# Cross attention as (P ctx) Wv with tiled products, transposed context straight into x3, and 38 zero products at the start

## The chip, the cores and the metric

The kernel runs on the eight cores of one Trainium2 chip. Each core takes 128 of the 256 rows of one of four sequences and computes them alone; no data passes between cores. The time is device microseconds of the slowest core. The words used for the engines are the profile's: PE is TensorE (PEld its weight loads), DVE is VectorE, ACT is ScalarE, POOL is GpSimd and SP issues the DMAs. A matmul takes a stationary operand (the weight load) and streams the columns of the moving one.

## The reference, cut to what matters

A decoder layer on x of shape (4, 256, 128), with a context of shape (4, 1601, 64); all fp32.

```python
x = x + self_attention(layernorm(x))       # 8 heads of 16, causal, a rank-one term per head on the scores
x = x + cross_attention(layernorm(x), ctx)
x = x + experts(layernorm(x))              # 8 experts, top 2, and a shared one, 128 -> 512 -> 128, gelu

def cross_attention(query, ctx):           # one head of width 128
    q, k, v = query @ Wq + bq, ctx @ Wk + bk, ctx @ Wv + bv
    return softmax(q @ k.T) @ v
```

The 1601 keys make 13 tiles of 128 (the last has 65). The experts' result is divided by its largest absolute value per row before it is added.

## The kernel before

Everything is one straight program per engine, written by hand; an engine runs its list in order and waits on semaphores, so the order in the code is the order on the chip. There is no scheduler. The PSUM is used by banks of 512 columns.

*Start.* `busy` runs zero products on PE (line 360) while x is loaded: 10 and then 13. Then come the masks of four heads (line 367), the transposes of the rows' means (379), of the reciprocal deviations `rstd` (392), the products for q, k and v (398 to 406). q and k are scaled on DVE (lines 753, 758).

*Self-attention.* `score_head` (line 411) makes scores of four heads at once, each on its own 32 rows of the array. DVE takes maxima two heads at a time (762), ACT the exponentials (641). Each head's two tiles of probabilities are transposed by PE (`turn_head`, 441), copied to SBUF (DVE 768, ACT for the last two), and multiplied with v by `sum_heads` (453), whose outputs are four groups of 32 columns of the array. Zero products (416) stand between these steps. DVE then makes the reciprocal of the eight denominators (780), spreads it over 128 columns, does the means and centring of Wv and Wout (787 to 795) and the query's bias term (797, 798), and scales the sums to `oT` (801).

*Cross attention.* The scores are (x Wq Wk') ctx': `qx` is the query after both weights (502 to 510, 813, 814), and line 521 multiplies it with four runs of keys (512, 512, 384 and 193). The values are made ahead: `context_values` (486) computes ctx Wv for all 13 tiles of keys, with ones for the bias, in the gaps in which PE waits for the query. ACT copies them to SBUF as `vx`. The probabilities are transposed (531) and multiplied with `vx` (543), 129 columns wide: the first column carries the mean, so that x2 needs no further mean. The first two runs have maxima of their own and are rescaled at the end, on DVE (853, 857). x2 is then transposed (566) and copied to `x3cT` (861).

*Experts.* `up(e)` (577) makes four products, ACT applies gelu to each (711), `down(e)` (592) sums four products. The first expert's up products use the unscaled `x3cT`, and DVE multiplies the result by `rstd` (`pre`, 868); the rest use `x3T` (864). The gate product (603) stands after up(0); from it POOL and DVE compute the routing weights: z (874), a power on POOL (350), and a chain of small operations to `mix` (890). DVE accumulates `acc` from every expert's `down` bank (900, 904). There are three down banks, so `down(3)` waits until `acc` has taken bank 0 (`down_taken`).

## Time and profile before

| what | value |
|---|---|
| median of 3 runs | 53.08 us (52.9 to 53.33) |
| the profiled execution | 53.04 us |
| its span on the slowest core, core 3 | 51.2 us (the other cores 48.8 to 51.1) |
| PE busy | 44.7 us, 87% of the span |
| DVE, ACT, POOL busy | 28.1, 26.4, 5.8 us |
| DMA | 6.86 MB, busy until about 25 us, then idle |

The span runs from the first to the last instruction of one core; the execution's own time is 1.8 us longer. A page of the profile shows one core. Busy shares don't say what limits a stretch; the chain of waits does, followed back from the last instruction. Matmuls overlap in the records, so the pace of a series is read from its starts, not from the duration of one.

### The profile page before, as it was taken

Reading aid. Unit: us, or ns where it says so; the run is one execution under the profiler, and the core shown is the slowest. Engines: PE = TensorE matmul, PEld = TensorE weight load, DVE = VectorE, ACT = ScalarE, POOL = GpSimd, SP = SyncE. Lnnn points to the kernel's source line nnn. Section 1 sums busy time; section 2 is a strip of 40 time slices with the busy share of each in tenths; the row PEclk is TensorE's granted clock in tenths of the full one; section 3 lists DMA queues with packets and bytes.
Section 4 is the critical chain, followed back from the end, with each engine's and each line's share of the span. In section 5 each row is a group of like instructions: output and inputs, shape, how many; then the busy total and the mean of one; then the engine's idle time right before and its main releaser. Section 6 shows DMA issues by size and latency. Waiting matters only on the chain.

```text
span 51.2 us, 1043 instructions; the slowest of 8 cores (48.8 to 51.2 us)
## 1 busy us (share of the span) xinstructions
PE 44.7 (87%) x373; PEld 39.1 (76%) x373; DVE 28.1 (55%) x95; ACT 26.4 (52%) x86; POOL 5.8 (11%) x19
## 2 busy tenths in 40 slices
PE   2980999999999999999999957999999999999500
PEld 2960899857677689965799927999999999999400
DVE  0913534459769964317996833605889445227440
ACT  0902023049992525672996940299957755862000
POOL 4800550000000001200000004093000000000000
PEclk9999999999999999999999999999999999999999
DMA  0489999999998999999400000000000000000001
GB/s 0 81 272 156 266 263 225 338 317 327 307 346 317 368 355 317 336 279 223 155 25 13 6 0 0 0 6 0 0 0 0 0 13 0 0 0 0 0 0 51
DMA packets 1669, 6.86 MB, mean 134 GB/s; under 512 B 320, under 2 KB 960, under 8 KB 1280
## 3 DMA queue, kind: packets, MB, share of 16 engines
q1 hardware_dynamic: 1520, 6.60, 43.5%
q10 hardware_dynamic: 144, 0.20, 1.3%
q8 instruction: 3, 0.05, 0.4%
q14 instruction: 2, 0.02, 0.1%
HBM read 6.73 MB, written 0.07 MB: 133 GB/s over the span
## 4 chain that ended last, share of the span: by engine, by line
PE 82%; DMA 8%; DVE 3%; issue 1%; ACT 1%; DVEq 0%
PE scores L577 16%; PE upper L592 16%; DMA x_in<-x_pack 8%; PE scores L521 5%; PE scores L453 4%; PE scores L441 4%; PE scores L486 4%; PE scores L543 3%; PE upper L531 3%; PE upper L543 2%; PE scores L367 2%; PE upper L416 2%; PE upper L486 2%; PE upper L406 2%; PE upper L404 2%; PE scores L416 1%
## 5 line engine op out<-in xcount | busy, mean ns | idle before, releaser
L711 ACT ACTIVATE hid<-scores,ffn_in 128x128 f32<-128x128 f32 x32 | 8.9, 378 | 3.1 <-PE scores L577 3.1
L592 PE MATMUL upper<-expert_in,hid 128*128 128x128 f32 x72 | 9.2, 275 | 0.0
L592 PEld LDWEIGHTS upper<-expert_in,hid 128*128 128x128 f32 x72 | 8.6, 192 | 0.0
L577 PE MATMUL scores<-x3T,expert_in 128*128 128x128 f32 x64 | 8.4, 276 | 0.0
L577 PEld LDWEIGHTS scores<-x3T,expert_in 128*128 128x128 f32 x64 | 7.7, 192 | 0.0
L904 DVE SCALAR_TENSOR_TENSOR acc<-upper,mix,acc 128x128 f32<-128x128 f32 x8 | 2.8, 351 | 4.0 <-PE upper L592 3.9
L321 POOL TENSOR_TENSOR rstd<-var_eps,minus_half 128x1 f32<-128x1 f32 (+1 forms) x3 | 1.8, 606 | 26.0 <-ACT squares L620 22.8
L360 PE MATMUL upper<-zeros 128*128 128x128 bf16 x27 | 3.5, 313 | 1.0 <-DVE zeros L725 1.0
L360 PEld LDWEIGHTS upper<-zeros 128*128 128x128 bf16 x27 | 3.0, 148 | 1.1 <-DVE zeros L725 1.0
L818 DVE TENSOR_REDUCE run_nmax<-scores 128x1 f32<-128x512 f32 (+2 forms) x4 | 2.2, 572 | 1.5 <-PE scores L521 1.5
L521 PE MATMUL scores<-cT,qx 128*128 128x512 f32 (+2 forms) x8 | 2.9, 499 | 0.0
L486 PE MATMUL scores<-wv,cT 65*128 65x129 f32 x18 | 2.7, 275 | 0.0
L441 PE MATMUL scores<-ident,probs 128*128 128x128 f32 x16 | 2.7, 280 | 0.0
L900 DVE SCALAR_TENSOR_TENSOR acc<-down_b_in,mix,acc 128x128 f32<-128x128 f32 x7 | 2.5, 352 | 0.2
L768 DVE COPY probsT<-scores 128x512 f32<-128x512 f32 x3 | 2.1, 689 | 0.9 <-PE scores L441 0.9
L453 PE MATMUL scores<-probsT,v 128*32 128x128 f32 x32 | 2.5, 279 | 0.0
L486 PEld LDWEIGHTS scores<-wv,cT 65*128 65x128 f32 x18 | 2.4, 194 | 0.0
L521 PEld LDWEIGHTS scores<-cT,qx 128*128 128x128 f32 x8 | 1.4, 190 | 1.2 <-issue 1.0
L367 PE MATMUL scores<-masks,identb 128*128 128x256 bf16 x4 | 1.0, 409 | 1.4 <-ACT masks L615 1.4
L641 ACT ACTIVATE probs<-scores,nmax 128x256 f32<-128x256 f32 x4 | 1.9, 476 | 0.7 <-DVE nmax L762 0.7
L543 PE MATMUL scores<-vx,cprobsT 128*128 128x129 f32 x16 | 2.1, 274 | 0.0
L531 PE MATMUL upper<-ident,cprobs 128*128 128x128 f32 (+1 forms) x13 | 2.0, 279 | 0.0
(159 smaller groups left out, 78.7 us busy)
## 6 DMA issues: line engine op xcount, KB each, us to landing
expert_in<-expert_w SPq DMA_DIRECT2D x3, 1536.0 KB, 15.8
down_b_in<-down_b SPq DMA_DIRECT2D x1, 576.0 KB, 20.7
cT<-ctxT SPq DMA_DIRECT2D x1, 400.2 KB, 7.6
cross_in<-cross_pack SPq DMA_DIRECT2D x1, 384.0 KB, 6.3
key_in<-key_pack ACTq DMA_DIRECT2D x1, 192.5 KB, 4.1
qv_in<-qv_pack SPq DMA_DIRECT2D x1, 129.0 KB, 4.7
x_in<-x_pack SPq DMA_DIRECT2D x1, 128.5 KB, 3.8
xT_in<-xT SPq DMA_DIRECT2D x1, 128.0 KB, 3.8
```

The costliest lines, as they stand in the source:

```text
L360: mm(prod[:, 0:P], zeros[:], zeros[:], start=True, stop=True)
L441: last = tr(bank[:, at + t * P:at + (t + 1) * P], probs[:, ORDER[n], t * P:(t + 1) * P], ident[:])
L453: last = mm(heads_bank[rows, :], head_values(t, h), probsT[:, h, t * P:(t + 1) * P], start=(h % 2 == 0 and t == 0), stop=(h % 2 == 1 and t ...
L486: last = mm(vx_bank[group][0:m, at:at + V], cT[0:KD + 1, j * P:j * P + m], wv[:], start=True, stop=True)
L521: mm(run_scores(i), qx[:], cT[:, lo:hi], start=True, stop=True).then_inc(cscore_filled, 1)
L531: last = tr(bank[0:m, n * P:(n + 1) * P], cprobs[:, j * P:j * P + m], ident[:])
L543: product = mm(bank, cprobsT[0:m, j, :], vx[0:m, j, :], start=(j == first), stop=(j == last))
L577: last = mm(scores[:, at:at + P], up_in(e, i), x3T[:] if e else x3cT[:], start=True, stop=True)
L592: last = mm(bank, hid[:, e % 4, i, :], down_in(e, i), start=(i == 0), stop=(e < E and i == IT - 1))
L711: a.activation(hid[:, e % 4, i, :], scores[:, at:at + P] if e else pre[:, i, :], ACT.Gelu, bias=ff("up_b")[:, e * IT + i:e * IT + i + 1]). ...
L900: link(d.scalar_tensor_tensor(out=acc[:], in0=down_b_in[:, e, :], scalar=mix[:, e:e + 1], in1=so_far, op0=ALU.mult, op1=ALU.add))
L904: last = d.scalar_tensor_tensor(out=acc[:], in0=down_bank[e % 3][:, 0:C], scalar=mix[:, e:e + 1], in1=acc[:], op0=ALU.mult, op1=ALU.add)
```

## The change

Cross attention is reassociated: the probabilities are multiplied with the raw context (64 wide), and the result, transposed as it comes, is multiplied with Wv once. That takes away the 13 products of `context_values` and their copies, and adds the raw context as a second input.

- The context's tiles 0 to 6 lie on partitions 0 to 63 of `cT` and tiles 7 to 12 on 64 to 127. Scores of a low and a high run use 64 rows of the array each (`score_step`), sums of low and high tiles 64 columns each (`sum_keys`). There are three steps of keys instead of four runs, and the key bias gets products of its own (`bias_step`).
- The weights are centred by seven products with a matrix `centre` (made by POOL) and with the biases, placed after the first transposes of self-attention; `own_x` puts the centred x into the bank `x_bank`, in which x1 and x2 are accumulated by products. It runs twice, since the bank is started anew.
- Denominators are spread, transposed and inverted over 128 columns: `rdenT` and `crdenT` are reciprocals of 128 x 128. Rescaling factors and the four parts of the cross denominator are transposed by PE.
- `x3` comes transposed from `wv` and `context`; the transpose of x2 is gone.
- 38 zero products stand at the start instead of 23, the transposes of the means ahead of two of the masks.
- Three experts' up products use `x3cT` and go through `pre`; the gate product stands after the fourth `up`, and `down(2)` waits for z.
- DVE takes all four maxima of self-attention before its copies. The key pack loses a matrix and the cross pack two; the second bias input of the experts is loaded before their last third.

Names in the diff below are those of the changed kernel: `bank(n, lo, hi)` is a part of PSUM bank n, `zeros`, `ident` and `centre` are constants. The diff shows PE's list where it differs, and two places on DVE.

```diff
-WARM_START = 10
-WARM_MASKED = 13
...
+WARM_START = 38
 WARM_SCORES = 10
-WARM_TURNS = [5, 6, 4]
+WARM_TURNS = [4, 6, 4]
+WARM_CROSS = 4
+RAW = 3
...
+STEPS = [((0, 2), (7, 9)), ((2, 4), (9, 11)), ((4, 7), (11, KT))]
...
+            def own_x():
+                mm(x_bank[:, 0:V], xT_in[:, 0:P], centre[:], start=True, stop=False)
+                mm(x_bank[:, V:], ident[:], root_eps[:], start=False, stop=False)
...
-            fill(turned_bank[1], WARM_TURNS[0])
...
+            pe.wait_ge(probs_ready, 3)
+            pe.wait_ge(centre_ready, 1)
+            pe.wait_ge(cross_loaded, 16)
+            mm(wout_bank, cf("woutT"), centre[:], start=True, stop=True)
+            mm(w2_bank, cf("wqT"), cf("wkT_twice"), start=True, stop=True)
+            mm(wv_bank, cf("wvT_twice"), centre[:], start=True, stop=True)
+            pe.wait_ge(root_bk_ready, 1)
+            mm(small_bank[:, 0:1], cf("wkT_twice"), cf("bq"), start=True, stop=True)
+            mm(small_bank[:, 1:2], cf("wqT"), root_bk[:], start=True, stop=True)
+            mm(small_bank[:, 2:3], cf("bq").to_broadcast([P, P]), cf("bk"), start=True, stop=True)
+            mm(small_bank[:, 3:4], centre[:, 1:V], cf("bv"), start=True, stop=True).then_inc(weights_filled, 1)
+            busy(spare, WARM_TURNS[0])
             turn_two(1)
+            busy(spare, WARM_TURNS[1])
+            turn_two(2)
             sum_two(0)
-            fill(turned_bank[2], WARM_TURNS[1])
-            turn_two(2)
+            turn_head(6, last_bank[0]).then_inc(probs_turned, 1)
             sum_two(1)
-            for n in range(2):
-                turn_head(6 + n, last_bank[n], 0).then_inc(probs_turned, 1)
+            turn_head(7, last_bank[1]).then_inc(probs_turned, 1)
+            own_x()
+            pe.wait_ge(last_ready, 1)
+            sum_heads(ORDER[6:7])
+            pe.wait_ge(den_ready, 1)
+            tr(den_bank, den_wide[:], ident[:]).then_inc(den_turned, 1)
             sum_two(2)
-            fill(bank_of(upper, 3), WARM_TURNS[2])
-            pe.wait_ge(rden_ready, 1)
-            tr(rden_bank, rden_wide[:], ident[:]).then_inc(rden_turned, 1)
-            for n in range(2):
-                pe.wait_ge(last_ready, n + 1)
-                last = sum_heads(ORDER[6 + n:7 + n])
-            last.then_inc(sum_filled, 1)
-            def context_values(runs):
-                for j in (j for run in runs for j in range(*run)):
-                    group = next(n for n, (a, b) in enumerate(VALUES) if a <= j < b)
-                    m, at = tile_rows(j), (j - VALUES[group][0]) * V
-                    last = mm(vx_bank[group][0:m, at:at + V], cT[0:KD + 1, j * P:j * P + m], wv[:],
-                              start=True, stop=True)
-                    if j == VALUES[group][1] - 1:
-                        last.then_inc(vx_filled, 1)
-            pe.wait_ge(cT_loaded, 16)
-            pe.wait_ge(ones_ready, 1)
-            pe.wait_ge(wv_ready, 1)
-            pe.wait_ge(cross_loaded, 16)
-            mm(prod[:, 2 * P:3 * P], cf("wqT"), cf("wkT_bk"), start=True, stop=True
-               ).then_inc(w2_filled, 1)
-            context_values(WAITING["heads"])
+            pe.wait_ge(last_ready, 2)
+            sum_heads(ORDER[7:8]).then_inc(sum_filled, 1)
...
+            def bias_step(n, high):
+                half = slice(high * KD, (high + 1) * KD)
+                mm(step_scores(n, high), small[half, 0:1].to_broadcast([KD, P]), keys(n, high), start=True, stop=False)
+            def score_step(n, high):
+                half = slice(high * KD, (high + 1) * KD)
+                return mm(step_scores(n, high), qx[half, :], keys(n, high), start=False, stop=True)
...
+            for high in range(2):
+                bias_step(0, high)
...
+            mm(qx_bank, w2[:], x2cT[:], start=True, stop=True)
+            mm(c_bank, x2cT[:], small[:, 1:2], start=True, stop=True).then_inc(qx_filled, 1)
+            for high in range(2):
+                bias_step(1, high)
             pe.wait_ge(rstd_ready, 2)
-            tr(prod[:, 0:P], rstd[:, 1, 0:1].to_broadcast([P, P]), ident[:]).then_inc(rstd_turned, 1)
-            context_values(WAITING["query"])
+            turned_column(qx_rstd_bank, rstd[:, 1, 0:1]).then_inc(rstd_turned, 1)
+            pe.wait_ge(wv_ready, 1)
+            bias_step(EARLY, 0)
...
+            for n in range(EARLY):
+                score_step(n, 0)
+                score_step(n, 1).then_inc(cscore_filled, 1)
+            score_step(EARLY, 0).then_inc(cscore_filled, 1)
+            bias_step(EARLY, 1)
+            score_step(EARLY, 1).then_inc(cscore_filled, 1)
...
+            def sum_keys(to, places, more=False):
+                low = [i for i in places if ORDER_KEYS[i] < LOW]
+                high = [i for i in places if ORDER_KEYS[i] >= LOW]
+                for n in range(max(len(low), len(high))):
+                    for group, some in enumerate((low, high)):
+                        if n < len(some):
+                            m = tile_rows(ORDER_KEYS[some[n]])
+                            last = mm(to[group * KD:(group + 1) * KD, :], ctx_in[0:m, ORDER_KEYS[some[n]], :],
+                                      cprobsT[0:m, some[n], :], start=(n == 0), stop=(not more and n == len(some) - 1))
+                return last
...
+            mm(x_bank[:, 0:V], oT[:], wout[:], start=False, stop=False)
+            mm(x_bank[:, 0:V], cf("bv").to_broadcast([P, P]), centre[:], start=False, stop=False)
+            pe.wait_ge(c_query_ready, 1)
+            turn_keys(0)
+            busy(bank(4, 0, P), WARM_CROSS)
+            turn_keys(1)
+            pe.wait_ge(ctx_loaded, 16)
+            pe.wait_ge(cprobsT_ready[0], 1)
+            sum_keys(early_bank[0], range(*TURNS[0][0:2])).then_inc(early_filled, 1)
+            turn_keys(2)
+            pe.wait_ge(rescale_ready, 1)
+            for n in range(EARLY):
+                last = turned_column(rescale_bank[:, n * P:(n + 1) * P], rescale[:, n:n + 1])
+            last.then_inc(rescale_turned, 1)
+            pe.wait_ge(cprobsT_ready[1], 1)
+            sum_keys(early_bank[1], range(*TURNS[1][0:2])).then_inc(early_filled, 1)
+            turn_keys(3)
+            pe.wait_ge(early_den_ready, 1)
+            parts = [early_den[:, 0:1], early_den[:, 1:2], cden[:, 2:3], cden[:, 3:4]]
+            for n, part in enumerate(parts):
+                last = mm(cden_bank, part.to_broadcast([P, P]), ident[:], start=(n == 0), stop=(n == 3))
+            last.then_inc(cden_turned, 1)
+            pe.wait_ge(cprobsT_ready[2], 1)
+            pe.wait_ge(cprobsT_ready[3], 1)
+            sum_keys(context_bank, range(TURNS[2][0], KT), more=True)
+            for n in range(EARLY):
+                pe.wait_ge(early_sum_ready, n + 1)
+                last = mm(context_bank, ident[:], early_sum[:, n, :], start=False, stop=(n == EARLY - 1))
+            last.then_inc(context_filled, 1)
+            pe.wait_ge(context_ready, 1)
+            mm(x3_bank, wv[:, 1:V], context[:], start=True, stop=True).then_inc(x3_filled, 1)
+            mm(x_bank[:, 0:V], context[:], wv[:], start=False, stop=True).then_inc(x2_filled, 1)
...
+            up(1)
+            pe.wait_ge(rstd_ready, 3)
+            turned_column(x3_rstd_bank, rstd[:, 2, 0:1]).then_inc(rstd_turned, 1)
+            up(2)
+            up(3)
...
+            dve.wait_ge(den_turned, 1)
+            link(d.reciprocal(rdenT[:], den_bank))
             dve.wait_ge(sum_filled, 1)
             d.tensor_tensor(oT[:], heads_bank, rdenT[:], ALU.mult).then_inc(oT_ready, 1)
...
+            for e in range(RAW):
+                dve.wait_ge(up_filled, e + 1)
+                d.tensor_tensor(pre[:, e], bank(e).rearrange("p (i t) -> p i t", i=IT),
+                                rstdT[:, 0:P].unsqueeze(1).to_broadcast([P, IT, P]), ALU.mult
+                                ).then_inc(pre_ready, 1)
```

The order of instructions shows it at three places. The first is PE in self-attention, from the ten zero products behind the last scores: before, then after (`banks` is any bank, `cross_in` the pack of cross-attention weights).

```order
L416 MATMUL upper<-zeros 128x128 x10
L441 MATMUL scores<-ident,probs 128x128 x4
L416 MATMUL scores<-zeros 128x128 x5
L441 MATMUL scores<-ident,probs 128x128 x4
L453 MATMUL scores<-probsT,v 32x128 x4
L416 MATMUL scores<-zeros 128x128 x6
L441 MATMUL scores<-ident,probs 128x128 x4
L453 MATMUL scores<-probsT,v 32x128 x4
L441 MATMUL scores<-ident,probs 128x128 x4
L453 MATMUL scores<-probsT,v 32x128 x4
```

```order
L381 MATMUL banks<-zeros 128x128 x10
L458 MATMUL banks<-ident,probs 128x128 x4
L489 MATMUL banks<-centre,cross_in 128x129
L490 MATMUL banks<-cross_in 128x128
L491 MATMUL banks<-centre,cross_in 128x129
L493 MATMUL banks<-cross_in 128x1
L494 MATMUL banks<-root_bk,cross_in 128x1
L495 MATMUL banks<-cross_in 128x1
L496 MATMUL banks<-cross_in,centre 128x1
L381 MATMUL banks<-zeros 128x118 x4
L458 MATMUL banks<-ident,probs 128x128 x4
L381 MATMUL banks<-zeros 128x118 x6
```

Transposes and sums alternated with zeros; now nine rows of weight products and zeros stand between the first and second transposes, and the sums come behind all of these rows.

The second is PE from the first transposes of cross-attention probabilities to the last sums; before, then after.

```order
L531 MATMUL upper<-ident,cprobs 128x128 x4
L486 MATMUL upper<-wv,cT 128x129
L531 MATMUL upper<-ident,cprobs 128x128 x4
L543 MATMUL scores<-vx,cprobsT 128x129 x4
L531 MATMUL upper<-ident,cprobs 128x128 x4
L531 MATMUL upper<-ident,cprobs 65x128
L543 MATMUL scores<-vx,cprobsT 128x129 x4
L543 MATMUL upper<-vx,cprobsT 128x129 x5
L566 MATMUL upper<-ident,x 128x128
```

```order
L557 MATMUL banks<-ident,cprobs 128x128 x4
L381 MATMUL banks<-zeros 128x128 x4
L557 MATMUL banks<-ident,cprobs 128x128 x4
L568 MATMUL banks<-cprobsT,ctx_in 64x128 x4
L557 MATMUL banks<-ident,cprobs 128x128 x3
L386 MATMUL banks<-ident,rescale 128x128 x2
L568 MATMUL banks<-cprobsT,ctx_in 64x128 x4
L557 MATMUL banks<-ident,cprobs 128x128
L557 MATMUL banks<-ident,cprobs 65x128
L596 MATMUL banks<-ident,early_den 128x128 x2
L596 MATMUL banks<-ident,cden 128x128 x2
L568 MATMUL banks<-cprobsT,ctx_in 64x128 x5
```

Whole products of 129 columns became half-array products of 128, with more transposes and four products for the denominator between them.

The third is PE from the first up product on; before, then after.

```order
L577 MATMUL scores<-x3cT,expert_in 128x128
L582 MATMUL upper<-ident,rstd 128x128
L577 MATMUL scores<-x3cT,expert_in 128x128 x3
L603 MATMUL upper<-ffn_in,x3T 128x8
L577 MATMUL scores<-x3T,expert_in 128x128 x8
L592 MATMUL upper<-expert_in,hid 128x128 x4
```

```order
L620 MATMUL banks<-x3cT,expert_in 128x128 x8
L386 MATMUL banks<-ident,rstd 128x128
L620 MATMUL banks<-x3cT,expert_in 128x128 x4
L620 MATMUL banks<-x3T,expert_in 128x128 x4
L648 MATMUL banks<-ffn_in,x3T 128x8
L633 MATMUL banks<-expert_in,hid 128x128 x8
```

The gate product (128x8) moved from behind the fourth up product to behind the sixteenth.

## Rows read from the trace of the kernel before

**Rows 1.** Span and mean granted clock, cores 1 and 3.
```profile
core 1: 48.8 us, clock 1.000
...
core 3: 51.2 us, clock 0.999
```

**Rows 2.** The page's part 4: the chain that ended last, shares by engine.
```profile
PE 82%; DMA 8%; DVE 3%; issue 1%; ACT 1%; DVEq 0%
```

**Rows 3.** Timeline of core 3: start us, us, engine, what, [idle before].
```profile
0.99 2.63 PE L360 MATMUL upper<-zeros 128*128 128x128 bf16 x23 [0.99 <-DVE zeros L725]
...
4.61 0.49 DVE L732 BATCH_NORM_STATS2 bn<-x_in 128x6 f32<-128x128 f32 x2 [1.76 <-DMA x_in<-x_pack]
...
8.11 1.06 PE L404 MATMUL upper<-xcT,wkg 128*128 128x128 f32 x4
...
9.96 0.78 PE L411 MATMUL scores<-k,q 32*128 32x256 f32 x8
```

**Rows 4.** The same of core 1.
```profile
3.79 0.49 DVE L732 BATCH_NORM_STATS2 bn<-x_in 128x6 f32<-128x128 f32 x2 [0.94 <-DMA x_in<-x_pack]
...
7.71 0.71 PE L411 MATMUL scores<-k,q 32*128 32x256 f32 x8 [0.17 <-DVE k L758]
```

**Rows 5.** Timeline of core 3 in self-attention, by engine.
```profile
11.21 0.71 PE L411 MATMUL upper<-k,q 32*128 32x256 f32 x8
...
11.86 0.73 PE L416 MATMUL upper<-zeros 128*128 128x128 bf16 x10
...
17.26 0.28 PE L475 MATMUL upper<-ident,rden_wide 128*128 128x128 f32 x1
...
17.46 0.64 PE L453 MATMUL scores<-probsT,v 128*32 128x128 f32 x8
...
18.03 0.49 PE L496 MATMUL upper<-cross_in 128*128 128x128 f32 x2
...
18.28 0.29 DVE L798 TENSOR_REDUCE b<-bq_wk 128x1 f32<-128x128 f32 x1
...
18.48 0.28 DVE L801 TENSOR_TENSOR oT<-scores,rdenT 128x128 f32<-128x128 f32 x1
...
11.51 0.48 ACT L641 ACTIVATE probs<-scores,nmax 128x256 f32<-128x256 f32 x1 [0.75 <-DVE nmax L762]
...
15.21 0.20 ACT L641 ACTIVATION_READ_ACCUMULATOR probs<-upper,nmax 128x1 f32 x1
```

**Rows 6.** The chain in order of time: start us, us, what.
```profile
12.59 0.44 PE scores L441 x4
...
22.33 2.69 PE scores L521 x8
...
30.64 0.30 DVE x3cT L861
...
32.34 0.24 PE upper L603 x2
...
44.29 0.89 PE scores L577 x8
...
48.83 0.35 DVE y L918
```

**Rows 7.** Groups by form: shapes, count, busy us, mean ns.
```profile
L780 DVE RECIPROCAL rden<-den 128x8 f32<-128x8 f32 x1 | 0.2, 193 | 0.0
```

**Rows 8.** Timeline of core 3 in the experts.
```profile
32.44 0.69 DVE L868 TENSOR_TENSOR pre<-scores,rstdT 128x512 f32<-128x512 f32 x1 [0.38 <-ACT rstdT L697]
...
33.05 0.16 DVE L874 TENSOR_TENSOR z<-upper,ffn_in 128x8 f32<-128x8 f32 x1
...
33.23 1.28 ACT L711 ACTIVATE hid<-pre,ffn_in 128x128 f32<-128x128 f32 x4 [0.85 <-DVE pre L868]
...
37.92 0.35 DVE L904 SCALAR_TENSOR_TENSOR acc<-upper,mix,acc 128x128 f32<-128x128 f32 x1
...
39.66 1.06 PE L592 MATMUL upper<-expert_in,hid 128*128 128x128 f32 x8
```

569 lines of the change are left out of this document (252 added, 317 removed).

## Prediction

> **What bounds the kernel now.** I read the list of cores first, then the chain of waits, then each engine in order of time. On the slowest core, core 3, the chain lies on TensorE for 82% of the span [rows 1, 2]. The reader should see four stretches. *Start*: x lands at 4.61, but the first attention scores are issued only at 9.96. The first 23 zero products take 2.63 us, about 0.107 us for 128 columns, which is TensorE at 1.2 GHz, and the four instructions of the keys' product still go at 0.21 us each, twice the later pace [rows 3]. The granted clock is 1.0 throughout, so only the pace shows this level. Core 1 sees x at 3.79 and issues scores at 7.71, so it needs 3.92 us where core 3 needs 5.35 [rows 3, 4]. It was already at 2.4 GHz there, and its span is 48.8 us against 51.2. *Attention*, from 9.96 to the scaled sum oT at 18.48, is 8.52 us, and its last owner is VectorE: the sums by head are issued from 17.46, but VectorE is still reducing the query bias (line 798) until oT [rows 5]. *Cross attention* has two parts: oT to the last score at 22.33 + 2.69 = 25.02 (6.54 us), and on to x3cT at 30.64 + 0.29 = 30.93 (5.91 us) [rows 5, 6]. *Experts*, 30.93 to the end of y at 49.18, are 18.25 us, nearly all TensorE at its pace.
>
> **Prices.** A whole fp32 product of 128 columns is two instructions: 0.89 / 4 = 0.223 us. One with 8 columns costs 0.24, so a product with a single column is as dear as one with 128. A transpose is 0.11, a zero product 0.056 once the clock is up [rows 5, 6]. In tiled products, the four heads' column tiles stream 0.44 us in all, but the next whole product starts 0.57 after they start, and they start 0.20 after the 0.11 us transpose before them. So going into tiles and coming out costs about 0.1 us each way, plus the weight load that nothing hides: 0.03 for 32 columns, 0.107 for 128 [rows 5]. The Trainium skill (TensorEngine Tiling (Array Packing), Key Properties) says that a change of tiling mode drains TensorE and that tiles run independently; its table gives up to 2x for a dimension of 64. The trace agrees on the drain, with the 0.1 us above. By the table alone, with no such boundaries, the sum below would be some 1.9 us lower.
>
> **The start** (38 zero products in place of 23, and the transposes of the means ahead of two of the four masks). 38 at 0.107 end at 0.99 + 4.07 = 5.06, just where the masks begin, so the pause of 1.4 us goes. Core 3 rose only after 5 us of real work behind that pause; core 1, where x came 0.8 us earlier and the pause was shorter, had its scores out in 3.92 us [rows 3, 4]. Without a pause I expect every core up between about 4 and 7. Then 4.61 + 3.92 = 8.53 is the best, 9.3 for a core that rises near 7; the slowest core decides, and I take 9.05. **-0.9 us**, bounds -1.4 and -0.4. The smaller key pack and VectorE's dropped memset lie beside this wait and give nothing.
>
> **Attention.** In time from the first scores: ScalarE's first exponential starts at 1.55 (11.51) and the eighth is out at 15.41, 5.45; VectorE's copies between its maxima cost some of these 3.9 us, and I take 3.7, so 5.2 [rows 5]. But TensorE's own list grows. The ten zeros end at 2.4, four transposes at 2.85; then seven new weight products (three of 129 or 128 columns, four of one column, 0.223 each) 1.6, four zeros 0.2, four transposes 0.44, six zeros 0.33, four transposes 0.44: 6.0. Then come two pairs of sums with two transposes behind each (0.67 + 0.22 twice) 7.8, own_x 0.45, the sums of one head alone 0.67, the transposed denominator 0.11, and the last sums (0.57): filled at 9.8 with the pipeline's tail. The eighth exponential has been out for over 2 us by then, so no engine hides these products. VectorE's reciprocal is now 128 wide. Its nearest row is 0.193 us for 8 columns, against 0.16 for a plain operation of that width (z), so about 0.0046 us a column and 0.75 us in all; it starts at 9.3 and ends at 10.05. oT at 10.1 instead of 8.52: **+1.6 us**. Bounds: 9.85 if the reciprocal is like a plain operation (0.29) and 10.6 if every column costs twice my slope [rows 5, 7, 8]. The Trainium skill (VectorE: DVE Perf Modes, First, the fixed hardware budget) has the reciprocal repeat its divide step 8 times; at the 0.96 GHz of its Specifications that is an estimated 1.2 us, and oT would be at 10.6. VectorE loses the means, centring and query bias that made oT late; TensorE is late in its place. ScalarE's three copies of weights end before oT.
>
> **oT to the last score.** The products of x1 and x2cT end 1.05 after oT starts, x2cT at 1.38. Bias products of step 0 run before it is ready and are free; the query product and the one-column c product go to 2.17, bias of step 1 (row tiles, 0.43 and two boundaries) to 2.8, the transpose of rstd to 3.2, qx at 3.53. Scores: each half of the array streams 256 + 256 + 384 columns, 1.5 us, beside the other half, after the bias of the third step (0.64, from 3.24). Last score at 5.57 instead of 6.54: **-1.0 us**, bounds -0.5 and -1.3. The price per column of a 64-row tile isn't in the trace; the four 32-row tiles in one block streamed 256 columns of fp32 in 0.43 us, the pace of a whole product, and I use that (0.64 in the row with its 0.107 load and 0.1 drain) [rows 5].
>
> **Last score to x3cT.** All in order on TensorE, counted from the end of the score stream: four products into the x bank 0.9 and the boundary 0.2 (1.1), transposes 0.44, zeros 0.22, transposes 0.44 (2.2), wait for VectorE's copy to 2.55, tiled sums 0.43, boundary, five transposes (3.65), boundary, sums 0.43, boundary, two transposes (4.6), four denominator products 0.89 (5.5), boundary, sums 0.65, boundary, two identity products 0.45 (6.95), tail, context 0.29 (7.45), product 0.54, x3cT 0.35: 8.4, or 8.2 after the last score lands, instead of 5.91. **+2.3 us**. The direct x3 saves the transpose at the end but costs a product; the tiled sums save 13 x 0.223 - 1.5 = 1.4, and eleven new products and three boundary pairs eat more than that. Bounds: +1.3 with free boundaries, +2.9 with boundaries twice as dear. ctx adds 0.4 MB to the transfers (13 x 64 columns), ahead of the experts; the last experts are wanted only 9 us into the expert stretch, so I take nothing for it. The second reciprocal is free, it ends before the context is filled.
>
> **Experts.** TensorE's work is the same, but the gate product moves from behind the first expert to behind the fourth, and three `pre` products of 0.69, each overlapping the next by 0.08 as pre and z do, stand ahead of z on VectorE. z came 33.05 - 30.93 = 2.12 after x3cT. Now: 8 products with the start 1.95, transpose with its tail 0.3, x3T 0.35, rstdT 0.3 (short operations of VectorE and ScalarE take 0.28 to 0.35, as oT and y do), three pre 1.9: 4.8. The first release of a down bank came at 38.27, 7.34 after x3cT, and now comes 2.7 later, at 10.0. The fourth down product was issued at 39.66, 8.7 after x3cT, and is due at the same 8.7 to 8.9 now; so it waits about 1.2 us, and nothing later wins that back [rows 6, 8]. **+1.25 us**, bounds +0.9 and +1.6. The pace of ScalarE's gelu from SBUF (0.30 us apart against TensorE's 0.223) costs 0.5 us inside that wait.
>
> **Sum.** -0.9 + 1.6 - 1.0 + 2.3 + 1.25 = +3.25. The profiled run took 53.04 (span 51.2 and 1.8 around it), 0.04 under the median: 53.04 + 3.25 = **56.3 us**.
>
> **Rivals.** *Slower still* (0.15): boundaries of 64-wide tiles cost twice, or the long reciprocal, or the clock falls back in the cross stage, where transposes and waits alternate: about 57.6. *The gate is covered* (0.12): the routing chain is quicker or the bank free earlier; only the last term goes, 55.0. *TensorE isn't what ends last* (faster, 0.08): tiles slip beside whole products and the extra products into waits, so that attention ends with ScalarE. Then the sums are filled soon after the eighth exponential: 5.2 + transposes, copy and sums 1.4 = 6.6, oT at 7.0 (-1.5), and after the last score the last exponential, transposes, copy, sums, context and x3 make 4.8 (-1.2): 53.04 - 0.9 - 1.5 - 1.0 - 1.2 + 1.25 = 49.7. It decides once about half of the 6.6 us between the two accounts is hidden. For it speaks that the weight products need nothing late; against it that TensorE takes products in order and is already the chain's owner. *The change balances out* (0.05): half of that, near 53. That a clock gain alone turns the sign is excluded: it is worth at most 1.4 us.
>
> **How the numbers follow.** Forecast 0.60, the rivals as given. The bounds of the terms, not all at their ends together, make 55.0 to 57.4; the slower rival stretches it to 57.6, and the covered gate with its own spread to 54.4. One per cent, 0.5 us, is about what can be told from no change. Faster 0.08, within 0.05, slower 0.87.
>
> **What would show it.** Scores issued 8.5 to 9.3 us into the slowest core; TensorE without a pause from the ten zeros to the head sums; a reciprocal of 0.6 to 1.2 us just before oT; oT about 10 us after the first scores; 8 us between the last cross score and x3cT; an idle TensorE of about 1.2 us before the fourth down product. I am wrong if TensorE idles through attention, if tiled sums start without a gap, or if z comes under 4 us after x3cT.

## The result, and the profile after

The changed kernel took **56.57 us** (median of 4 runs, 56.39 to 56.7) against 53.08 us: 1.065 times the time before (95% interval 1.060 to 1.071), inside the forecast range and 0.3 us above the forecast. The profiled execution took 56.70 us, with a span of 54.8 us on core 6. (One of the six executions of the run called e10 below had a granted clock of 0.85 to 0.93 on cores 4 to 7 and took 56.09 us; it is left out of the comparisons.) Here is its page, part 1, then part 4 (shares of the chain by engine), then one DMA issue of part 6 (KB, us to landing).

```profile
PE 47.9 (87%) x420; PEld 41.5 (76%) x420; DVE 25.8 (47%) x73; ACT 25.2 (46%) x86; POOL 7.8 (14%) x28
...
PE 66%; DVE 13%; issue 10%; POOLq 3%; ACT 1%; POOL 1%; DVEq 0%
...
ctx_in<-ctx SPq DMA_DIRECT2D x1, 416.0 KB, 7.5
```

TensorE works 3.2 us more, VectorE 2.3 us less. That the chain's share of PE falls from 82% [rows 2] to 66% doesn't mean that TensorE matters less: about 10 us of the chain now run through rstd, a 4 us row called "issue", and the router on POOL and DVE. In the second half of that row VectorE is still scaling the first experts' products and making z (35.94 to 37.89, shown below), for which GpSimd waits. That is the new bound in the experts. The added ctx transfer lands 7.5 us after its issue at 3.04, long before the context sums at 26.9.

The chain in order of time on core 6 (start us, us, what), with the rows that cut it into the prediction's five stretches and those inside them that the text uses:

```profile
0.98 4.24 PE banks L381 x38
5.21 0.43 PE banks L393 x2
...
8.82 0.71 PE banks L434 x8
...
11.83 0.49 PE banks L489 x2
...
17.74 0.27 PE banks L510
18.03 0.97 DVE rdenT L805
19.03 0.30 DVE oT L807
...
23.94 0.49 PE banks L528 x3
24.47 0.49 PE banks L479 x2
...
25.63 0.45 PE banks L557 x4
...
26.94 0.66 PE banks L568 x8
...
28.30 0.59 PE banks L568 x8
...
31.69 0.30 DVE context L840
32.04 0.49 PE banks L607 x2
...
33.88 4.06 issue
37.94 1.70 POOLq L83
...
42.69 0.36 DVE acc L888
43.09 1.16 PE banks L633 x8
...
52.37 0.35 DVE y L902
```

Against [rows 3, 5, 6], in us (x3cT ends at 32.92, y at 52.72):

| stretch | before | after | difference | forecast |
|---|---|---|---|---|
| start to first scores | 9.96 | 8.82 | -1.14 | -0.9 |
| to oT | 8.52 | 10.21 | +1.69 | +1.6 |
| to the end of the last cross score | 6.54 | 5.40 | -1.14 | -1.0 |
| to the end of x3cT | 5.91 | 8.49 | +2.58 | +2.3 |
| to the end of y | 18.25 | 19.80 | +1.55 | +1.25 |
| sum | | | +3.54 | +3.25 |

Every term has the forecast's sign and lies within its bounds. The rest of the profile tells which of the reasons hold. First the timeline of core 6 at the start (start us, us, engine, what, [idle before]):

```profile
3.81 0.31 ACT L659 ACTIVATE masks<-x_in 128x128 bf16<-128x128 f32 x1 [1.38 <-DMA x_in<-x_pack]
...
5.00 0.64 PE L393 MATMUL banks<-masks,identb 128*128 128x256 bf16 x2
5.43 0.63 PE L386 MATMUL banks<-ident,mean_var 128*128 128x128 f32 x2
```

and of core 3, whose copy of the masks starts at 4.24:

```profile
5.00 0.50 PE L393 MATMUL banks<-masks,identb 128*128 128x256 bf16 x2
5.34 0.38 PE L386 MATMUL banks<-ident,mean_var 128*128 128x128 f32 x2
...
8.13 0.71 PE L434 MATMUL banks<-k,q 32*128 32x256 f32 x8
```

Two readings. Two transposes in 0.63 us are the pace of 1.2 GHz, in 0.38 that of 2.4: core 3 had risen by 5.3 us, core 6 only by 6.7, where four zero products take 0.23 us, though both ran the same zeros without a pause; the granted clock column reads 0.99 to 1.0 for all cores. And the masks' input was ready at 4.12 on core 6 and at 4.55 on core 3, but both begin at 5.00, when the last of the 38 zeros has gone through. The path at the start now begins with the zeros, not with x.

The experts on core 6, as in [rows 8]:

```profile
35.94 1.89 DVE L852 TENSOR_TENSOR pre<-banks,rstdT 128x512 f32<-128x512 f32 x3 [0.34 <-ACT rstdT L659]
...
37.18 2.53 PE L633 MATMUL banks<-expert_in,hid 128*128 128x128 f32 x16
37.74 0.15 DVE L858 TENSOR_TENSOR z<-banks,ffn_in 128x8 f32<-128x8 f32 x1
...
39.55 1.06 PE L620 MATMUL banks<-x3T,expert_in 128*128 128x128 f32 x8
...
41.34 1.06 PE L620 MATMUL banks<-x3T,expert_in 128*128 128x128 f32 x8
...
43.09 1.16 PE L633 MATMUL banks<-expert_in,hid 128*128 128x128 f32 x8 [0.70 <-DVE acc L888]
```

z comes 4.82 us after x3cT (2.12 before), and the fourth down product waits 0.70 us for the first release of a down bank at 43.04, 10.12 after x3cT. The first two down products last 2.37 us from start to start (37.18 to 39.55) where the pace is 1.79, so 0.58 is lost there: they follow gelu, whose twelve tiles from `pre` come 0.30 us apart. The fourth starts at 43.09 instead of 42.23 (41.34 and eight instructions at the pace, 0.89), so 0.86 from start to start is lost at the wait that the profile puts at 0.70. Together 1.44 us.

### The profile page after: what moved, and what is told of

Its sections match the earlier page's. It is cut to its first block, busy times and chain, and to the rows that moved or that the text cites. A ratio compares the mean times of both kernels' runs of the same rounds, so it can differ in the third digit from the quotient of the medians.

```text
span 54.8 us, 1128 instructions; the slowest of 8 cores (53.7 to 54.8 us)
## 1 busy us (share of the span) xinstructions
PE 47.9 (87%) x420; PEld 41.5 (76%) x420; DVE 25.8 (47%) x73; ACT 25.2 (46%) x86; POOL 7.8 (14%) x28
## 4 chain that ended last, share of the span: by engine, by line
PE 66%; DVE 13%; issue 10%; POOLq 3%; ACT 1%; POOL 1%; DVEq 0%
PE banks L381 10%; PE banks L633 10%; PE banks L620 5%; PE banks L524 4%; PE banks L458 4%; PE banks L568 4%; POOLq L83 3%; PE banks L469 3%; PE banks L393 3%; PE banks L434 2%; PE banks L528 2%; PE banks L557 2%; PE banks L386 2%; DVE rdenT L805 2%; PE banks L596 2%
## 5 line engine op out<-in xcount | busy, mean ns | idle before, releaser
L633 PE MATMUL banks<-expert_in,hid 128*128 128x128 f32 x72 | 9.7, 284 | 0.8 <-DVE acc L888 0.7
L633 PEld LDWEIGHTS banks<-expert_in,hid 128*128 128x128 f32 x72 | 9.0, 191 | 1.1 <-DVE acc L888 0.9
L748 ACT ACTIVATE hid<-banks,ffn_in 128x128 f32<-128x128 f32 x24 | 6.7, 365 | 3.0 <-PE banks L620 2.9
L381 PE MATMUL banks<-zeros 128*128 128x128 bf16 (+1 forms) x66 | 6.6, 273 | 1.0 <-DVE zeros L762 1.0
L381 PEld LDWEIGHTS banks<-zeros 128*128 128x128 bf16 x66 | 5.9, 129 | 1.4 <-DVE zeros L762 1.0
L620 PE MATMUL banks<-x3T,expert_in 128*128 128x128 f32 x48 | 6.3, 275 | 0.0
L620 PEld LDWEIGHTS banks<-x3T,expert_in 128*128 128x128 f32 x48 | 5.8, 192 | 0.0
L684 ACT ACTIVATE probs<-banks,nmax 128x256 f32<-128x256 f32 x8 | 3.7, 483 | 0.9 <-DVE nmax L796 0.9
L748 ACT ACTIVATE hid<-pre,ffn_in 128x128 f32<-128x128 f32 x12 | 3.6, 388 | 0.8 <-DVE pre L852 0.8
L620 PE MATMUL banks<-x3cT,expert_in 128*128 128x128 f32 x24 | 3.0, 278 | 0.3 <-DVE x3cT L843 0.3
```

The costliest lines, as they stand in the source:

```text
L381: last = mm(to, zeros[:], zeros[:, 0:to.shape[1]], start=True, stop=True)
L620: last = mm(bank(e % 4, i * P, (i + 1) * P), up_in(e, i), x3T[:] if e >= RAW else x3cT[:], start=True, stop=True)
L633: last = mm(to, hid[:, e % 4, i, :], down_in(e, i), start=(i == 0), stop=(e < E and i == IT - 1))
L684: a.activation(probs[:, h, :], score(h), ACT.Exp, bias=nmax[:, n:n + 1], accum_out=den1[:, h:h + 1]).then_inc(probs_ready, 1)
L748: a.activation(hid[:, e % 4, i, :], pre[:, e, i, :] if e < RAW else bank(e % 4, i * P, (i + 1) * P), ACT.Gelu, bias=ff("up_b")[:, e * IT + ...
```

## Experiments

The runs are called e1 to e13, without a fifth. The medians stand beside the kernel before run on the same chip (53.03 to 53.2 us). Differences are against the 56.57 us of the changed kernel unless it is said otherwise.

### The gate's place

```diff
-RAW = 3
+RAW = 1
...
             up(0)
-            up(1)
             pe.wait_ge(rstd_ready, 3)
             turned_column(x3_rstd_bank, rstd[:, 2, 0:1]).then_inc(rstd_turned, 1)
-            up(2)
-            up(3)
+            pe.wait_ge(x3T_ready, 1)
             mm(gate_bank, x3T[:], ff("gate_w"), start=True, stop=True).then_inc(gate_filled, 1)
+            up(1)
...
-                if 4 <= e + 2 < EX:
+                if e + 2 < EX:
                     up(e + 2)
```

> The changed kernel with one thing put back: the gate product stands behind the first expert's up products again (and only that expert's pre-activations are scaled on VectorE, from the second on x3T is the operand), all else as changed. Theory (TensorE idles 0.70 us and its down products stretch because the routing chain starts at z, 4.8 us after x3cT, where it started at 2.1 in the kernel before): z comes 2.5 to 3.0 us after x3cT, TensorE does not idle ahead of the fourth down product, and 1.0 to 1.5 us of the 1.55 that the experts lost come back: 55.1 to 55.6 us. Rival (the experts lost their time to gelu reading its input from SBUF and to the bank order, the routing chain only happens to end there): under 0.4 us comes back, 56.2 or more, and down(3) still waits.

Measured (e1): 55.65 us, 1.047 (1.039 to 1.054), so 0.9 us came back; x3cT to y is 18.90 us instead of 19.80. z comes 2.74 us after x3cT and no down product waits. But TensorE waits for x3T ahead of the gate, and the first down product stands behind two experts (core 1):

```profile
34.46 0.27 PE L386 MATMUL banks<-ident,rstd 128*128 128x128 f32 x1
34.85 0.29 DVE L846 SCALAR_TENSOR_TENSOR x3T<-x3cT,banks 128x128 f32<-128x128 f32 x1 [1.50 <-PE banks L386]
...
35.28 0.36 PE L646 MATMUL banks<-ffn_in,x3T 128*128 128x8 f32 x2 [0.55 <-DVE x3T L846]
```

The mechanism is the theory's, its size just under the stated 1.0. A further run put the gate behind the second expert (RAW = 2):

> The changed kernel with the gate product behind the second expert's up products (behind the fourth in the changed kernel, behind the first in e1_gate_early, which won 0.9 us but left TensorE idle 0.55 us for x3T and had two ups ahead of the first down product). Two experts are scaled on VectorE, z between them. Theory (the routing chain is covered as soon as z comes before about 3.5 us after x3cT, and the rest that e1 did not bring back is TensorE's wait for x3T): no idle ahead of the gate product, z at 2.6 to 2.9 us after x3cT, 54.7 to 55.2 us. Rival (e1 won all there is, what remains is the longer path of squares, rstd and x3T itself): 55.5 us or more.

Measured (e11): 55.25 us, 1.042 (1.034 to 1.049). z comes 2.74 us after x3cT as in the run before, the gate product waits for nothing, and x3cT to y is 18.57 us. So 1.23 of the 1.55 us are the late routing chain. The 0.32 that stay against the 18.25 before lie in the first down product, which lasts 1.20 us from start to start instead of 0.89 (core 6):

```profile
36.39 1.36 PE L633 MATMUL banks<-expert_in,hid 128*128 128x128 f32 x8
...
37.59 1.06 PE L620 MATMUL banks<-x3T,expert_in 128*128 128x128 f32 x8
```

The time is 0.05 us above the theory's range and 0.25 under the rival's.

### The start

```diff
-WARM_START = 10
+WARM_START = 25
```

(13 more follow it in the kernel before, so 38 instead of 23.)

> The kernel before with 38 zero products ahead of the masks instead of 23, nothing else. Theory (the pause of TensorE ahead of the masks held the clock at its lower level): TensorE is at the faster pace when the keys' product runs on every core, and the first scores come 0.5 to 0.9 us earlier on the slowest core: 52.2 to 52.6 us. Rival (the 38 cold products, 4.1 us of them, themselves end after x has landed and hold the masks back, so that nothing is won, or the clock rises no earlier): 53.0 or more.

Measured (e2): 51.85 us (51.73 to 52.06), 0.976 (0.971 to 0.981). This edit alone makes the kernel before 1.3 us faster, more than either account had (the theory's range began at 52.2): the slowest core has its scores out at 9.02 instead of 9.96, and the cores end within 1.3 us of each other instead of 2.4. From the masks to the first scores no core needs more than 4.00 us, where six cores of the kernel before, with pauses of 0.77 to 1.44 us ahead of the masks, needed 4.42 to 4.90. With 17 in that line (30 in all):

> The kernel before with 30 zero products ahead of the masks (23 in it, 38 in the changed one), nothing else. At 0.107 us they end at 4.2 us. Theory (what the zeros buy is the early clock, and it needs TensorE busy up to the masks; on cores where x lands early, 38 cold zeros end a microsecond after x and hold the masks back): the pause is at most 0.8 us, cores with early x gain up to 0.8, cores with late x may lose the early clock again: 51.4 to 52.3 us, and the pace of the keys' product on each core follows the length of its pause. Rival (only the count matters, each zero less costs): between 52.3 and 53.0, the first scores at 9.4 or later on the slowest core.

Measured (e9): 52.22 us, but in two groups: four executions from 51.64 to 51.85 and four from 52.59 to 53.12, a spread of 1.5 us where the version with 38 has 0.33. In each of the four longer ones, one or two cores take 50.8 to 51.2 us and all others 50.0 or less, with a granted clock of at least 0.99 everywhere. The slowest is the profiled one, and shows what such a core does. Core 5 in it, where x came late:

```profile
0.99 3.38 PE L360 MATMUL upper<-zeros 128*128 128x128 bf16 x30 [0.99 <-DVE zeros L725]
...
5.12 1.01 PE L367 MATMUL scores<-masks,identb 128*128 128x256 bf16 x4 [0.76 <-ACT masks L615]
...
8.17 1.06 PE L404 MATMUL upper<-xcT,wkg 128*128 128x128 f32 x4
...
10.01 0.82 PE L411 MATMUL scores<-k,q 32*128 32x256 f32 x8
```

and core 4 in the same execution:

```profile
4.33 0.60 PE L367 MATMUL scores<-masks,identb 128*128 128x256 bf16 x4 [0.24 <-ACT masks L615]
...
7.71 0.71 PE L411 MATMUL scores<-k,q 32*128 32x256 f32 x8
```

and core 1:

```profile
5.05 0.60 PE L367 MATMUL scores<-masks,identb 128*128 128x256 bf16 x4 [0.88 <-ACT masks L615]
...
8.43 0.71 PE L411 MATMUL scores<-k,q 32*128 32x256 f32 x8
```

Core 5 is [rows 3] over again: a pause of 0.76 us, the keys' product at 0.21 us an instruction, scores 4.89 us after the masks. Core 4 paused 0.24 us and needs 3.38. The theory let the length of the pause decide on each core, and that did not hold: core 1 paused 0.88 us and core 3 0.53, and both need 3.38, while cores 0, 2 and 7, whose masks waited for nothing, need 4.02 to 4.39. On cores 1 and 4 the pace had risen before the pause (their 30 zeros last 3.17 and 3.11 us instead of 3.38). What the runs show is this: with TensorE busy up to the masks no core was as late as core 5, with a pause some were, and the slowest of eight cores decides the time. How long the pause is depends on where x lands on each core, which the kernel does not set.

### Zeros between the transposes

```diff
-WARM_TURNS = [4, 6, 4]
-WARM_CROSS = 4
+WARM_TURNS = [0, 0, 0]
+WARM_CROSS = 0
```

> The changed kernel without the fourteen zero products that stand between the transposes of self-attention (4 and 6) and of cross attention (4); the 38 at the start and the 10 behind the scores stay. Theory (TensorE's list in order is the path in both stretches, so every zero costs its 0.056 us): oT comes 0.5 us earlier and x3cT 0.2 more, 55.8 to 56.0 us in all. Rival (the zeros fill waits for ScalarE's exponentials and keep the clock at its upper level): no gain or a slower pace of the products behind, 56.5 or more.

Measured (e3): 56.15 us (56.04 to 56.22), 1.057 (1.052 to 1.063), slower than the theory's 55.8 to 56.0. It gained 0.4 us, and x3cT starts at 32.10 instead of 32.57. The pace behind them stays at 0.223 us a product. On core 4 oT starts 9.70 us after the first scores instead of 10.21, so the ten zeros of self-attention (0.56 us) lie on the path almost whole. The four of cross attention won nothing: the last score to x3cT takes 8.49 us with and without them.

### What makes oT late

Head sums in one tiled block behind all transposes, by fours, and the transposed denominator ahead of them:

```diff
             turn_two(2)
-            sum_two(0)
             turn_head(6, last_bank[0]).then_inc(probs_turned, 1)
-            sum_two(1)
             turn_head(7, last_bank[1]).then_inc(probs_turned, 1)
             own_x()
-            pe.wait_ge(last_ready, 1)
-            sum_heads(ORDER[6:7])
             pe.wait_ge(den_ready, 1)
+            pe.wait_ge(probsT_ready[0], 1)
             tr(den_bank, den_wide[:], ident[:]).then_inc(den_turned, 1)
-            sum_two(2)
+            pe.wait_ge(probsT_ready[1], 1)
+            sum_heads(ORDER[0:4])
+            pe.wait_ge(probsT_ready[2], 1)
             pe.wait_ge(last_ready, 2)
-            sum_heads(ORDER[7:8]).then_inc(sum_filled, 1)
+            sum_heads(ORDER[4:8]).then_inc(sum_filled, 1)
```

> The changed kernel with self-attention's head sums gathered in one block at the end: all transposes first, then the heads 0, 2, 4, 6 and 1, 3, 5, 7 by fours, so that all four column tiles work at once and TensorE goes into tiles once instead of four times; the denominator is transposed ahead of the block. The same products. Theory (TensorE's own list, with four trips into tiles whose blocks use two tiles of four or one, is what makes oT late, and the reciprocal hangs on the transposed denominator): the block streams 0.9 us, the reciprocal runs beside it, and oT starts 8.1 to 8.5 us after the first scores instead of 10.2: 54.5 to 55.0 us. Rival (ScalarE's exponentials and the copies of the transposes end last anyway): oT moves by under 0.7 us, 56.0 or more.

Measured (e6): 54.53 us, 1.027 (1.020 to 1.034): 2.0 us. oT starts 8.26 us after the first scores. Core 5:

```profile
15.54 0.31 PE L507 MATMUL banks<-ident,den_wide 128*128 128x128 f32 x1
...
15.78 1.08 PE L469 MATMUL banks<-probsT,v 128*32 128x128 f32 x32
...
15.89 0.96 DVE L804 RECIPROCAL rdenT<-banks 128x128 f32<-128x128 f32 x1 [0.26 <-PE banks L507]
...
17.00 0.29 DVE L806 TENSOR_TENSOR oT<-banks,rdenT 128x128 f32<-128x128 f32 x1 [0.15 <-PE banks L469]
```

All 32 instructions of the sums stream in 0.9 us, where four blocks of 0.45 stood before: 0.9 us saved. Three trips into tiles fewer, at some 0.23 each (0.1 in, 0.1 out, 0.03 for a load), make 0.7. The reciprocal runs beside the block instead of behind it, 0.4. This division is an estimate from the rows, no run parts the three; together they make the 2.0 us. None of it was needed by the reassociation; it is the order of TensorE's list.

```diff
             mm(wout_bank, cf("woutT"), centre[:], start=True, stop=True)
-            mm(w2_bank, cf("wqT"), cf("wkT_twice"), start=True, stop=True)
-            mm(wv_bank, cf("wvT_twice"), centre[:], start=True, stop=True)
...
             sum_heads(ORDER[7:8]).then_inc(sum_filled, 1)
+            mm(small_bank[:, 0:1], cf("wkT_twice"), cf("bq"), start=True, stop=True)
...
+            mm(wv_bank, cf("wvT_twice"), centre[:], start=True, stop=True).then_inc(weights_filled, 1)
```

> The changed kernel with six of the seven weight products (query times key weights, value weights, the four of one column; all but the centred output weights) moved from between the transposes of self-attention to behind the head sums, where TensorE waits for the reciprocal and oT. Nothing left out. Theory (they lie on the path because TensorE works in order and no engine hides it, the one-column ones as dear as the others): the sums are filled 1.3 us earlier; the six then stand ahead of x1 and give back what is not covered by the wait of 0.9 us, so x1 is issued 0.6 to 0.95 us earlier: 55.6 to 56.0 us. Rival (ScalarE's exponentials end last and the products were hidden): x1 comes 0.4 us later instead, 56.9 or more.

Measured (e4): 55.85 us (five executions from 55.76 to 56.01, one at 56.63), 1.054 (1.048 to 1.060), 0.7 us less. On core 1 oT starts 8.94 us after the first scores instead of 10.21, so all six products (1.34 us) left that path. 0.5 us of it is lost at x1: oT ends at 18.00, but the six products stand ahead of x1, which starts at 18.64 (after 0.14 us in the changed kernel). x3cT is 0.85 us earlier.

```profile
18.64 0.39 PE L520 MATMUL banks<-wout,oT 128*128 128x129 f32 x2
```

The exponentials did not hide them.

### Two tiles or one

```diff
-                low = [i for i in places if ORDER_KEYS[i] < LOW]
-                high = [i for i in places if ORDER_KEYS[i] >= LOW]
+                low = list(places)
+                high = []
...
-            mm(x3_bank, wv[:, 1:V], context[:], start=True, stop=True).then_inc(x3_filled, 1)
+            mm(x3_bank, wv[0:KD, 1:V], context[0:KD, :], start=True, stop=True).then_inc(x3_filled, 1)
```

> The changed kernel with all thirteen context sums in one column tile of 64 instead of two side by side (the lower 64 rows of the context alone; the two products with the value weights then read 64 rows). The result is the same sum. Theory (two column tiles do stream beside each other at the pace of one whole product each, and the sums are on TensorE's path): each of the three blocks grows by two products of 0.223, 1.1 to 1.35 us in all, 57.7 to 57.9 us. Rival (two tiles share something, weight loads or the write side, so that side by side gains little; or the wait for the copies covers the difference): at most 0.4 us, 57.0 or less.

Measured (e7): 57.68 us, 1.085 (1.080 to 1.091), 1.1 us more. The three blocks last 1.06, 1.09 and 1.31 us where they last 0.66, 0.66 and 0.87. Six products more in line (1.34 us) became 1.27 us. So two column tiles of 64 stream beside each other at full pace. The Trainium skill (TensorEngine Tiling (Array Packing), Key Properties) says that tiles run independently; the trace agrees with these numbers.

### The end of cross attention

The four products into `x_bank` behind the context sums, one transpose instead of four denominator products (GpSimd's additions are left out of the diff):

```diff
-            own_x()
-            mm(x_bank[:, 0:V], oT[:], wout[:], start=False, stop=False)
-            mm(x_bank[:, 0:V], cf("bv").to_broadcast([P, P]), centre[:], start=False, stop=False)
             pe.wait_ge(c_query_ready, 1)
             turn_keys(0)
...
-            for n, part in enumerate(parts):
-                last = mm(cden_bank, part.to_broadcast([P, P]), ident[:], start=(n == 0), stop=(n == 3))
-            last.then_inc(cden_turned, 1)
+            turned_column(cden_bank, early_den[:, 0:1]).then_inc(cden_turned, 1)
...
             last.then_inc(context_filled, 1)
+            own_x()
```

> The changed kernel with two edits in the end of cross attention. The four products into the x bank (centred x, its constant, x1's and the value bias) move from behind the last score to behind the context sums, where TensorE waits 0.64 us for the context; and GpSimd adds the four denominator parts, so that one transpose of 0.11 us takes the place of four products of 0.223. Theory (TensorE's list in order owns the 8.4 us between last score and x3cT): 0.9 and 0.78 us leave the list, 0.3 comes back at the context, and part is lost to VectorE's copies that then end last: 0.7 to 1.1 us, 55.5 to 55.9 us. Rival (exponentials and copies own the stretch and the products stand in waits): under 0.3 us, 56.3 or more.

Measured (e8): 56.27 us, 1.057 (1.051 to 1.063), 0.3 us less. **The theory fell here**: 1.7 us of products left the list between the last score and the context, and x3cT came 0.29 us earlier. The trace (core 1) says where the rest went:

```profile
25.21 0.63 PE L561 MATMUL banks<-ident,cprobs 128*128 128x128 f32 x4 [0.63 <-ACT cprobs L705]
...
29.64 0.84 PE L572 MATMUL banks<-cprobsT,ctx_in 128*64 128x128 f32 x10 [0.51 <-ACT cprobsT L660]
...
31.85 0.39 PE L608 MATMUL banks<-context,wv 128*128 128x128 f32 x2
```

The first transposes start only 0.26 us earlier than at 25.47, as they now wait 0.63 for the first exponential; the last block waits 0.51 for ScalarE's copies; and behind the context the four products overran their wait by 0.3. TensorE owned this stretch, but its followers stood a few tenths behind. So the next version changed the order between the blocks: all transposes, then all sums in one block, the division on one column, two of the four x products in front and two in the wait for the context. The diff is against the changed kernel and shows TensorE's order alone, without the x products and the four denominator products, which move as said.

```diff
             turn_keys(0)
-            busy(bank(4, 0, P), WARM_CROSS)
             turn_keys(1)
-            pe.wait_ge(cprobsT_ready[0], 1)
-            sum_keys(early_bank[0], range(*TURNS[0][0:2])).then_inc(early_filled, 1)
             turn_keys(2)
...
-            sum_keys(early_bank[1], range(*TURNS[1][0:2])).then_inc(early_filled, 1)
             turn_keys(3)
+            sum_keys(early_bank[0], range(*TURNS[0][0:2])).then_inc(early_filled, 1)
+            pe.wait_ge(cprobsT_ready[1], 1)
+            sum_keys(early_bank[1], range(*TURNS[1][0:2])).then_inc(early_filled, 1)
...
             sum_keys(context_bank, range(TURNS[2][0], KT), more=True)
+            turned_column(cden_bank, early_den[:, 0:1]).then_inc(cden_turned, 1)
```

> The changed kernel with the end of cross attention in another order, the same sums. All four groups of transposes first, then the three groups of context sums in one tiled block; GpSimd adds the denominator parts and VectorE divides on one column, so that one transpose and a copy on ScalarE replace four products and the 128 wide reciprocal; the centred x stays behind the last score, x1 and the value bias go into the wait for the context. Theory (TensorE's order and its trips into tiles own the stretch, but e8_fewer_in_line showed the exponentials only 0.3 us behind it at its start and the copies 0.5 at its end, so products must leave from between the blocks, not only from its start): the block starts at about 3.1 us after the last score and streams 1.6 us, the context is filled at 5.7, x3cT at 7.0 to 7.3 instead of 8.4: 55.0 to 55.5 us. Rival (exponentials, copies and the rescaling own the stretch now, whatever TensorE's order): 0.3 to 0.6 us as in e8, 55.9 or more.

Measured (e12): 55.04 us, 1.040 (1.033 to 1.047), 1.5 us less; last score to x3cT takes 7.0 us instead of 8.5. It is 1.2 us less than e8; no run has the new order alone, without the narrow division and without the zeros left out. All 13 context products (26 instructions) are one row now, on core 1:

```profile
27.50 1.80 PE L573 MATMUL banks<-cprobsT,ctx_in 128*64 128x128 f32 x26
```

### Together

> The changed kernel with all that the runs so far point to, everything computed: head sums in one block by fours with the denominator transposed ahead of it (e6, 2.0 us), no zero products between transposes (e3, 0.4), the value weights' product behind the head sums, the cross end of e12 and the gate place of e11. Theory (the losses lie one after the other in different stretches and add up; what the change itself wins, the early clock and the shorter way to the cross scores, stays): 56.6 - 2.0 - 0.7 - 1.3 - 1.6 = 51.0, 50.6 to 51.5 us, and so faster than the kernel before and than the kernel before with 38 zeros (51.85). Rival (ScalarE's exponentials and the copies become the bound in both attentions, as they did in e8): 51.9 us or more.

Measured (e10): **51.33 us** (51.19 to 51.36), 0.969 of the kernel before (0.963 to 0.974). Its stretches on core 1 are 8.87, 7.53, 5.4, 7.0 and 18.59 us: against before -1.1, -1.0, -1.1, +1.1 and +0.3, together -1.8, and the profiled execution took 51.19, 1.85 under 53.04. So the reassociated kernel still pays 1.1 us at the end of cross attention, but has the early clock, the shorter way to the scores and a faster self-attention. The early clock does not come from the reassociation: the kernel before has it too with 38 zeros, and against that one (e2) e10 is ahead by 0.4 us by the ratios, 0.5 by the medians. Whether the kernel before would gain as much from an order of its own like e6's was not run, so that the reassociation itself pays is not shown.

> The kernel of e10_best with 34 zero products at the start instead of 38, nothing else. In it, and in the changed kernel, the masks start at 5.00 us on every core whose zeros all ran at 0.107 us, though their own inputs were ready 0.4 to 1.3 us earlier (masks' copy at 3.38 to 4.29 us, 0.31 long): the zeros now set the start. Theory (four zeros less let the slowest core begin 0.43 us earlier, and the pause that opens is at most 0.2 us, too short to cost the early clock): 50.8 to 51.1 us. Rival (with 34, as with the 30 of e9, the clock rises later on some core in some executions, and the slowest of eight decides): 51.3 us or more, with a wider spread than e10's 51.19 to 51.36.

Measured (e13): **50.96 us** (50.90 to 51.14), 0.964 (0.960 to 0.968). The masks start at 4.58 instead of 5.00 on the slowest core, the first scores at 8.62 instead of 8.87. The spread is 0.24 us, against 0.17 for e10, and nothing like the 1.5 of e9. This is the fastest version; it takes 10% less than the changed kernel, and 0.6 us (by the ratios) to 0.9 us (by the medians) less than the kernel before with 38 zeros.

## Why the prediction held, step by step

- **Start**: forecast -0.9, measured -1.14. That filling the pause brings the clock up earlier is shown by e2; e9 shows a core that is late after a pause, and also that the pause's length does not decide alone. The working was wrong in one point: it let the path begin where x lands and put the best case at 4.61 + 3.92. The path began at 5.00 at the last zero on every core that had not risen by then; that core 6 had x 0.8 us earlier than core 3 before brought nothing. From the masks on it is 3.8 us against 4.9. The text had seen that 38 zeros end "just where the masks begin", and took this for free; e13 prices it at 0.25 us by the first scores, 0.4 by the median. A later start and a shorter way offset each other, so the number is nearer than its working.
- **Attention**: +1.6, measured +1.69. The eighth exponential was out at 5.24 (forecast 5.2), TensorE was busy without a pause, and the products that the change adds are on the path (e4). The terms up to the third group of transposes add to 5.86, where the text has 6.0; it was 6.16 (14.98 on core 6). The reciprocal of 128 columns took 0.96 us, not the 0.75 of the slope; the 1.2 us worked out from the Trainium skill (VectorE: DVE Perf Modes, First, the fixed hardware budget) was too much by about as much as 0.75 was too little.
- **oT to the last score**: -1.0, measured -1.14. That 64-row tiles stream beside each other at the pace of whole products was an assumption; for column tiles e7 shows it. For the row tiles the trace of core 6 does: eight instructions of 256 columns stand in a row of 1.25 us, where one after the other at the pace of a whole product they would take 1.78.

```profile
22.65 1.25 PE L528 MATMUL banks<-cT,qx 64*128 64x256 f32 x8
```

- **Last score to x3cT**: +2.3, measured +2.58. The account by TensorE's list gave the right length, since TensorE was the owner by a few tenths. What it implied, that each product removed is worth its 0.223 us, is wrong (e8: 0.3 of 1.7). The 0.3 us that the sum missed arise early in it. Counted from the last score, and with the text's places less its 0.2, the first block of sums starts at 2.51 (forecast 2.35) and the five transposes behind it end at 3.87 (28.30 on core 6; forecast 3.45); from there on the difference stays at 0.4 and ends at 0.3.
- **Experts**: +1.25, measured +1.55. z at 4.8 (forecast 4.8), first release at 10.12 (forecast 10.0). The idle time of TensorE was 0.70 and not the 1.2 us forecast, since 0.58 is lost at the first two down products, which the text had put inside that wait at 0.5. The fourth down product came 10.17 after x3cT instead of 8.73, 1.44 later. So the term was mis-sized by 0.2 us at that product and by 0.1 behind it, where the next up product starts 1.00 us later instead of 0.89. e11 gives back 1.23, as the mechanism has it.
- **Rivals**: that the gate is covered fell with the 0.70 us wait; that TensorE is not what ends last fell with e4 and e6, but is half true at the end of cross attention; no boundary costs twice: a context block of 0.45 us stands between its neighbours for 0.59 us, with 0.10 ahead of it (27.91 to 28.23 for two transposes of 0.11).
- **The sum**: the five terms missed by -0.24, +0.09, -0.14, +0.28 and +0.30 us, so the +0.3 of the whole is partly a matter of misses that cancel.

## What to carry to other kernels

Before you add products to an engine that works in order, count its list from the first thing it waits for to the result, and compare with when the other engines are done: in self-attention six weight products cost 1.3 us of path though ScalarE computed beside them. When you take products away, ask how far behind the next owner stands, or the saving stops after a few tenths; in cross attention removing 1.7 us of work won 0.3, and a new order of the blocks with much of the same work removed won 1.5. Trips into tiled products and half filled tiles are a cost of order, and a single block with every tile in use, and with the reciprocal beside it, removed 2.0 us with the same products.

## What was not expected of the hardware

- TensorE's pace rises at different times on cores that do the same: with 38 zeros without a pause, two fp32 transposes took 0.38 us at 5.03 on cores 4 and 5 and still 0.63 us at 5.43 on cores 0, 1, 6 and 7, with a granted clock of at least 0.99 for all. What tells these cores apart stays open.
- A pause of 0.24 us at the start left core 4 at the upper level in the run with 30 zeros; core 5, with 0.76 us, was at the lower level for over 4 us after it; core 1, with 0.88 us, stayed at the upper level. All are of one execution.
- A reciprocal of 128 x 128 from PSUM costs 0.96 us on VectorE, against 0.193 us for 8 columns [rows 7]; on one column it takes 0.16.
